# Conditioning stage with a semaphore per weight and its work in order of need, and semaphores zeroed one phase later

### Which function is being tuned?

```python
# c: [16, 256], one conditioning vector per sequence
mod = silu(c) @ W_mod + b_mod            # layer 0: [16, 1536], six shifts, scales and gates
ss1 = c @ film1_w + film1_b              # layer 1: [16, 512], scale and shift of attention
ss2 = c @ film2_w + film2_b              # layer 1: the same for the MLP
ada = silu(c @ ada1_w + ada1_b) @ ada2_w + ada2_b   # layer 2: [16, 1536]
shift = silu(c) @ W_ada.T + b_ada        # layer 3: [16, 256]
# and then, in order, on x [16, 256, 256]:
# layer 0: attention (16 heads of 64), MLP;  layer 1: attention (1 head), MLP
# layer 2: attention (16 heads of 16), MLP;  layer 3: attention (16 heads of 64), experts (8, top 512 tokens each)
```

### What does the change do?

The set-up block goes away: its seven loads are issued at the end of conditioning's loads, and its three fills on GpSimd run beside them. In conditioning each weight has its own semaphore; loads and products are ordered ada1, ada2, rows, W_mod, film, W_ada; the products with W_mod's columns come last; the bias and scale operations on VectorE take two chunks of 128x16 in one operation and write `mod` straight from PSUM. The semaphores of a phase are kept until the phase behind it, where SyncE sets them to zero at the end of its own stream; one block more at the very end zeroes those of the experts.

```diff
-def semaphores(nc, prefix):
-
-    with ExitStack() as ctx:
-        made = []
-
-        def sem(name):
-            made.append(ctx.enter_context(nc.semaphore(f"{prefix}_{name}")))
-            return made[-1]
-
-        yield sem
-        with nc.Block() as block:
-            @block.gpsimd
-            def _(pool):
-                for s in made:
-                    pool.sem_clear(s)
+def semaphores(nc, g, prefix):
+
+    ctx, made = ExitStack(), []
+
+    def sem(name):
+        made.append(ctx.enter_context(nc.semaphore(f"{prefix}_{name}")))
+        return made[-1]
+
+    yield sem
+    g["used_ctx"].close()
+    g["used"], g["used_ctx"] = made, ctx
+
+
+def clear_used(engine, g):
+    for s in g["used"]:
+        engine.sem_clear(s)
 
...
+        first_in, ada1_in, ada2_in, rows_in, mod_in, film_in, w_ada_in = (
+            sem(n) for n in ("first_in", "ada1_in", "ada2_in", "rows_in", "mod_in", "film_in", "w_ada_in"))
+        rest_in, stored, made, silu_done, h_done, h1_done = (sem(n) for n in ("rest_in", "stored", "made", "silu", "h", "h1_done"))
+        ada_done, row_done, film_done, col_done = sem("ada_done"), sem("row_done"), sem("film_done"), sem("col_done")
+        cleared, raw_done, gate_done, gain_done, moved_done, mod_done = (
+            sem(n) for n in ("cleared", "raw_done", "gate_done", "gain_done", "moved_done", "mod_done"))
...
-            sp.dma_start(c_t[:], chunked(t["c_t"])).then_inc(loaded, 16)
-            sp.dma_start(g["cols"][:], t["cols"]).then_inc(loaded, 16)
-            sp.dma_start(rows_b[:], t["rows"].partition_broadcast(B)).then_inc(loaded, 16)
-            for dst, name in ((w_mod, "L0_cond_W_mod"), (film[0], "L1_cond_film1_w"),
-                              (film[1], "L1_cond_film2_w"), (ada1, "L2_cond_ada1_w"),
-                              (ada2, "L2_cond_ada2_w"), (w_ada, "W_ada_t")):
-                sp.dma_start(dst[:], chunked(t[name])).then_inc(loaded, 16)
-            sp.dma_start(g["x"][:], t["x"].rearrange("b (t p) d -> p (b t) d", p=P)).then_inc(x_in, 16)
-            sp.wait_ge(v, 1)
+            sp.dma_start(c_t[:], chunked(t["c_t"])).then_inc(first_in, 16)
+            sp.dma_start(g["cols"][:], t["cols"]).then_inc(first_in, 16)
+            sp.dma_start(ada1[:], chunked(t["L2_cond_ada1_w"])).then_inc(ada1_in, 16)
+            sp.dma_start(ada2[:], chunked(t["L2_cond_ada2_w"])).then_inc(ada2_in, 16)
+            sp.dma_start(rows_b[:], t["rows"].partition_broadcast(B)).then_inc(rows_in, 16)
+            sp.dma_start(w_mod[:], chunked(t["L0_cond_W_mod"])).then_inc(mod_in, 16)
+            for j in range(2):
+                sp.dma_start(film[j][:], chunked(t[f"L1_cond_film{j + 1}_w"])).then_inc(film_in, 16)
+            sp.dma_start(w_ada[:], chunked(t["W_ada_t"])).then_inc(w_ada_in, 16)
+            sp.dma_start(g["x"][:], t["x"].rearrange("b (t p) d -> p (b t) d", p=P)).then_inc(rest_in, 16)
+            for name in ("ident", "hmask", "neg_ident", "head_sel", "pair_sel", "fold"):
+                sp.dma_start(g[name][:], t[name]).then_inc(rest_in, 16)
+            sp.dma_start(g["wg"][:], chunked(t["wg_t"])).then_inc(rest_in, 16)
+            sp.wait_ge(gate_done, 8)
             sp.dma_start(t["gate_rows"].rearrange("g b d -> b g d"), gates[:]).then_inc(stored, 16)
+            sp.wait_ge(rest_in, 16 * 8)
             sp.wait_ge(stored, 16)
-            sp.wait_ge(x_in, 16)
+
+        @block.gpsimd
+        def _(pool):
+            nc.gpsimd.memset(g["ones"][:], 1.0).then_inc(made, 1)
+            nc.gpsimd.memset(g["ones_r"][:].bitcast(F32), 1.0).then_inc(made, 1)
+            nc.gpsimd.memset(g["mhalf"][:], -0.5).then_inc(made, 1)
+            pool.wait_ge(made, 3)
...
-            act.wait_ge(loaded, 16 * 9)
+            act.wait_ge(first_in, 32)
             nc.scalar.activation(silu_c[:], c_t[:], ACT.Silu).then_inc(silu_done, 1)
-            act.wait_ge(mm_done, 2)
+            act.wait_ge(h_done, 1)
...
+            pe.wait_ge(first_in, 32)
+            pe.wait_ge(ada1_in, 16)
+            for j in range(2):
+                last = columns(h_ps, j, ada1, j, c_t)
+            last.then_inc(h_done, 1)
+            pe.wait_ge(ada2_in, 16)
+            pe.wait_ge(h1_done, 2)
+            for n in range(3):
+                row(ada_ps[n][0:B, :], ada2, 512 * n, 512, h1).then_inc(ada_done, 1)
+            pe.wait_ge(mod_in, 16)
             pe.wait_ge(silu_done, 1)
+            row(row_ps[0:B, 0:256], w_mod, 512, 256, silu_c)
+            row(row_ps[0:B, 256:512], w_mod, 1280, 256, silu_c).then_inc(row_done, 1)
+            pe.wait_ge(film_in, 32)
+            for part in range(2):
+                for j in range(4):
+                    last = columns(film_ps, 4 * part + j, film[part], j, c_t)
+            pe.wait_ge(w_ada_in, 16)
+            for j in range(2):
+                last = columns(film_ps, 8 + j, w_ada, j, silu_c)
+            last.then_inc(film_done, 1)
             for j, col in enumerate((0, 1, 2, 3, 6, 7, 8, 9)):
-                columns(ps[0], j, w_mod, col, silu_c)
-            for j in range(4):
-                columns(ps[0], 8 + j, film[0], j, c_t)
-            for j in range(4):
-                columns(ps[0], 12 + j, film[1], j, c_t)
-            for j in range(2):
-                columns(ps[0], 16 + j, w_ada, j, silu_c)
-            row(ps[1], w_mod, 512, 256, silu_c)
-            for k in range(KD):
-                last = nc.tensor.matmul(ps[1][0:B, 256:512], silu_c[:, k, :], w_mod[:, k, 1280:1536],
-                                        start=(k == 0), stop=(k == KD - 1))
-            last.then_inc(mm_done, 1)
-            for j in range(2):
-                last = columns(ps[2], j, ada1, j, c_t)
-            last.then_inc(mm_done, 1)
-            pe.wait_ge(h1_done, 2)
-            pe.wait_ge(memz, 1)
-            for n, bank in enumerate((ps[1], ps[2], ps[3])):
-                last = row(bank, ada2, 512 * n, 512, h1)
-            last.then_inc(mm_done, 1)
+                last = columns(col_ps, j, w_mod, col, silu_c)
+            last.then_inc(col_done, 1)
...
         def _(dve):
-            mod, cols = g["mod"], g["cols"]
-            done = [0]
-            chain = chained
-
-            def step(ins):
-                done[0] += 1
-                ins.then_inc(chain, 1)
-                dve.wait_ge(chain, done[0])
-
-            dve.wait_ge(loaded, 16 * 9)
-            step(nc.vector.memset(mod[:], 0.0))
-            dve.wait_ge(mm_done, 1)
-            step(nc.vector.tensor_copy(colraw[:], ps[0][:, 0:18 * B].rearrange("p (j b) -> p j b", b=B)))
-            nc.vector.tensor_copy(raw[:, 0:512], ps[1][0:B, :]).then_inc(memz, 1)
-            dve.wait_ge(memz, 1)
-
-            def biased(j, bias, plus=0.0):
-                step(nc.vector.tensor_scalar(colraw[:, j, :], colraw[:, j, :], cols[:, bias:bias + 1], plus,
-                                             ALU.add, ALU.add))
-
-            bm = COL_AT["L0_cond_b_mod"]
-            for j, col in enumerate((0, 1, 2, 3, 6, 7, 8, 9)):
-                biased(j, bm + col, 1.0 if j in (2, 3, 6, 7) else 0.0)
-            for part, base in ((0, 8), (1, 12)):
...
-            for half, name, bias in ((0, "L0a", "L0_cond_b_out"), (1, "L0m", "L0_cond_b2")):
...
-            nc.vector.engine_nop().then_inc(v, 1)
+                V.tensor_tensor(gates[:, at, :], row_ps[0:B, 256 * half:256 * half + 256], rows_b[:, r:r + 256], ALU.add)\
+                    .then_inc(gate_done, 1)
+                dve.wait_ge(gate_done, 5 + 2 * half)
+                V.tensor_tensor(gates[:, at + 1, :], gates[:, at, :], rows_b[:, ROW_AT[bias]:ROW_AT[bias] + 256], ALU.mult)\
+                    .then_inc(gate_done, 1)
+
+            dve.wait_ge(first_in, 32)
+            dve.wait_ge(film_done, 1)
+            for n, (name, norm) in enumerate((("L1a", "L1_cond_norm1_w"), ("L1m", "L1_cond_norm2_w"))):
+                bias = f"L1_cond_film{n + 1}_b"
+                V.scalar_tensor_tensor(gain[:, n, :, :], part(film_ps, 4 * n), 1.0, wide(bias), ALU.add, ALU.add).then_inc(gain_done, 1)
+                V.tensor_tensor(shifts(name), part(film_ps, 4 * n + 2), wide(bias, 2), ALU.add).then_inc(mod_done, 1)
+                dve.wait_ge(gain_done, n + 1)
+                V.tensor_tensor(scales(name), gain[:, n, :, :], wide(norm), ALU.mult).then_inc(mod_done, 1)
+            V.tensor_tensor(moved[:], part(film_ps, 8), wide("L3_cond_b_ada"), ALU.add).then_inc(moved_done, 1)
+            V.tensor_copy(scales("L3a"), wide("L3_cond_ln1_g")).then_inc(mod_done, 1)
+            dve.wait_ge(moved_done, 1)
+            V.tensor_tensor(shifts("L3a"), moved[:], wide("L3_cond_ln1_b"), ALU.add).then_inc(mod_done, 1)
+            dve.wait_ge(col_done, 1)
+            for name, j, col in (("L0a", 0, 0), ("L0m", 4, 6)):
+                V.tensor_tensor(shifts(name), part(col_ps, j), wide("L0_cond_b_mod", col), ALU.add).then_inc(mod_done, 1)
```

(132 more changed lines are left out.)

### What does the profiler show before the change?

How to read it: one execution, slowest core, us unless ns; L and a number is a source line. 1 busy time by engine, 2 the same in 40 slices (tenths; PEclk the granted TensorE clock), 3 DMA queues, 4 the chain that set the end, 5 groups by cost and what they waited for, 6 DMA issues and landing times. The chain is left out here.

```text
span 3741.9 us, 71958 instructions
## 1 busy us (share of the span) xinstructions
PE 3219.6 (86%) x26636; PEld 2628.5 (70%) x26636; DVE 2298.1 (61%) x4257; ACT 1712.5 (46%) x3102; POOL 809.2 (22%) x644
## 2 busy tenths in 40 slices
PE   5899999997988877979999699699999999971686
PEld 3677777775977767967777588477777776761576
DVE  3556665655656655657777566566656656637664
ACT  1344444443543324545455354466666666610353
POOL 1211111111111101112232211312212222130453
PEclk8999999998999888989999799799999999965798
DMA  4000000001010000010000000100000000030243
GB/s 146 10 6 6 6 3 6 6 6 32 23 31 0 0 0 24 0 64 0 0 0 0 30 17 23 49 1 0 0 0 0 0 0 0 0 115 2 77 117 66
DMA packets 64848, 80.79 MB, mean 22 GB/s; under 512 B 9730, under 2 KB 56706, under 8 KB 64500
## 3 DMA queue, kind: packets, MB, share of 16 engines
q1 hardware_dynamic: 58628, 71.27, 6.4%
q0 software_dynamic: 6144, 8.52, 1.2%
HBM read 66.93 MB, written 12.85 MB: 21 GB/s over the span
## 5 line engine op out<-in xcount | busy, mean ns | idle before, releaser
L1385 POOL TENSOR_TENSOR L0a_prob<-L0a_prob 128x1024 f32<-128x1024 f32 x48 | 117.1, 2439 | 570.9 <-PE L0a_o L1743 570.9
L1487 ACT ACTIVATE L0a_prob<-L0a_st 128x512 f32<-128x512 f32 x256 | 138.7, 596 | 201.1 <-PE L0a_st L1710 174.4
L1391 POOL TENSOR_TENSOR L3a_shift<-L3a_neg,L3a_mx 128x256 fp32r<-128x256 f32 x128 | 95.8, 749 | 555.9 <-DVE L3a_mx L1968 553.9
L1487 ACT ACTIVATE L3a_prob<-L3a_st 128x512 f32<-128x512 f32 x256 | 138.7, 596 | 128.5 <-PE L3a_st L1710 128.5
L1968 DVE TENSOR_REDUCE L0a_mx<-L0a_s 128x2 f32<-128x512 f32 x256 | 164.4, 684 | 39.3 <-PE L0a_s L1686 37.5
L2286 ACT ACTIVATE L2a_prob<-L2a_st 128x512 f32<-128x512 f32 x256 | 132.2, 603 | 117.6 <-PE L2a_st L2326 117.6
L1958 DVE SCALAR_TENSOR_TENSOR L3a_qk_lo<-L3a_raw,cols_sb,L3a_qk_hi 128x256 fp32r<-128x256 f32 x256 | 156.5, 651 | 36.6 <-ACT L3a_qk_hi L1478 36.6
L1968 DVE TENSOR_REDUCE L3a_mx<-L3a_s 128x2 f32<-128x512 f32 x256 | 163.8, 680 | 18.1 <-PE L3a_s L1686 18.1
L2563 DVE TENSOR_REDUCE L2a_mx<-L2a_s 128x2 fp32r<-128x512 f32 x256 | 163.5, 681 | 15.2 <-PE L2a_s L2326 15.2
L1907 DVE RECIPROCAL L0a_rsum<-L0a_sum 128x256 f32<-128x256 f32 x16 | 28.1, 1758 | 197.7 <-PE L0a_sum L1758 176.1
L1907 DVE RECIPROCAL L3a_rsum<-L3a_sum 128x256 f32<-128x256 f32 x16 | 28.1, 1758 | 174.4 <-PE L3a_sum L1758 155.3
(11 more groups left out here) (633 smaller groups left out, 11846.6 us busy)
## 6 DMA issues: line engine op xcount, KB each, us to landing
moe_stage<-in_moe_w SPq DMA_DIRECT2D x16, 1024.0 KB, 9.0
x_sb<-in_x SPq DMA_DIRECT2D x1, 4096.0 KB, 24.6
L0a_gate<-gate_rows SPq DMA_DIRECT2D x32, 128.0 KB, 3.8
L0m_gate<-gate_rows SPq DMA_DIRECT2D x32, 128.0 KB, 3.8
L2a_gates<-gate_rows SPq DMA_DIRECT2D x2, 2048.0 KB, 12.5
L2m_gate<-gate_rows SPq DMA_DIRECT2D x32, 128.0 KB, 3.8
out_x<-x_sb SPq DMA_DIRECT2D x1, 4096.0 KB, 14.2
token_rows<-x_sb SPq DMA_DIRECT2D x1, 4096.0 KB, 27.7
```

What stands on the lines that cost most here:

```text
L1385: nc.gpsimd.tensor_tensor(both[:, :, :, 0:N], both[:, :, :, 0:N], both[:, :, :, N:2 * N], ALU.add).then_inc(halves_done, 1)
L1391: nc.gpsimd.tensor_tensor(shift[:, u % 4, :, :, :], neg64[:].unsqueeze(1).unsqueeze(1).to_broadcast([P, 2, TT, 64]), mx[:, u % 2, :, :].un ...
L1487: A(prob[:, u % 4, h, :], st_ps[u % 2][h][:], ACT.Exp, scale=64 ** -0.5).then_inc(p_done, 1)
```

### What were the times without the change?

| what | value |
|---|---|
| median of three runs | 3744.56 us |
| the profiled execution: its time, its span | 3743.7 us, 3741.9 us |
| TensorE busy in the span | 3219.6 us (86%) |
| VectorE, ScalarE, GpSimd busy | 2298.1, 1712.5, 809.2 us |

### What was expected?

The prediction took the strictly sequential first 63 us and the zeroing blocks, where every engine stands still, as the places the change acts; 3744.6 - 22 - 28 gave about 3694 us, range 3684 to 3703 us.

### What happened to the run time?

Faster: a run takes 1.5% less time than it did.

The changed kernel takes 3686.35 us (median of four runs, 3681.84 to 3687.16) against 3743.82 us of the kernel before (3736.95 to 3746.08, four runs). The ratio is 0.9847, 95% interval 0.983 to 0.9864: 57.5 us less. The profiled execution took 3681.84 us, with a span of 3680.0 us and a mean granted clock of 0.934.

What follows compares the result with a forecast made beforehand.

Steps and rivals of the forecast that it cites:

- 22 us from conditioning: Conditioning, the first 63 us: earlier loads and overlapped products start the next phase at about 41 us, saving about 22 us.
- 28 us from the zeroing blocks: Between phases: zeroing moves into the next phase's SyncE stream, so blocks of 27.6 us behind seven phases and routing go.
- TensorE's 28.3 us fit in behind the arrivals: Conditioning: TensorE's products follow the weights' arrivals with 5 or 6 us of waits for ada2, ending near 38 us.
- The gates' part runs under later products: Conditioning: the gates' part, done before by VectorE until 59.27 us, runs under later products.
- VectorE ends the stage: End of conditioning: four short VectorE operations and the engines' meeting follow the last product; next phase at about 41 us.
- x near 32 us: Conditioning: the load of x, issued some 6 us earlier, lands near 32 us and hides.
- The blocks go whole: Zeroing blocks behind the seven phases and routing, 27.6 us, vanish entirely; the experts' block stays at about the same price.
- may stay at the higher clock across the shorter gaps: Between phases: TensorE may keep the higher clock across shorter gaps, a few us more saved.
- The way to the other side: TensorE's 3220 us busy: mean clock falling from 0.929 to 0.914 gives back 52 us, 3746 us; slower by over 0.2%: 0.02.

### Why was the prediction right, and which of its sizes were off?

The kernel was forecast to take 3694 us (3684 to 3703) and took 3686.35 us against 3743.82 us. The forecast had two terms, 22 us from conditioning and 28 us from the zeroing blocks. Both mechanisms hold. The size of the first was too small by 7 us in the trace, about what the whole forecast was off (7.7 us); the 28 us of the second lie inside the interval of what its run alone measured. So the number wasn't saved by errors that cancel, but the time came near the low end of the range, and the two steps quoted below missed.

**The main cause.** Two stretches in which the engines mostly waited were shortened, and they add. With the zeroing moved alone the kernel took 3710.2 us, 33.8 us less than 3744.0 us; with the new conditioning alone 3715.77 us, 28.2 us less. The product of the two ratios, 0.9841, agrees with the 0.9847 (0.983 to 0.9864) of the whole change. The 29.3 us of conditioning fall into four parts by the traces. With all weights awaited before the first product the next phase started at 42.94 us instead of 33.94 us: 9.0 us are the overlap of products with loads. That run against the kernel before gives the rest: 3.8 us for weights that land earlier, 6.2 us for a shorter stretch of products (22.1 instead of 28.3 us), and 10.4 us behind the last product (1.0 instead of 11.4 us), where VectorE's many small operations, the store of the gates and a zeroing block of 0.8 us used to stand. The last part is the largest.

**Conditioning: 22 us forecast, 29.3 us by the trace.** The step that failed is "TensorE's 28.3 us fit in behind the arrivals", with a last product near 38 us. It took the busy time of the kernel before as a constant of the work. The products ended at 30.9 us, and a good 6 us of the 7 us of the miss are TensorE's own time: it is busy for 27.8 us in conditioning before and for 21.5 us after, with the same 100 matmuls. Here are rows of the kernel before (start, duration, engine, line, operation), and one of the changed kernel:

```profile
23.59 7.01 PE L122 MATMUL c_ps<-c_silu,c_wmod 128*128 128x16 f32 x32 [23.59 <-ACT c_silu L112]
...
30.44 6.99 PE L122 MATMUL c_ps<-c_t,c_film 128*128 128x16 f32 x32
...
47.55 0.15 PEld L128 LDWEIGHTS c_ps<-c_ada,c_h 128*16 128x16 f32 x1 [0.70 <-issue]
48.28 0.10 PEld L128 LDWEIGHTS c_ps<-c_ada,c_h 128*16 128x16 f32 x1 [0.58 <-issue]
48.71 0.10 PEld L128 LDWEIGHTS c_ps<-c_ada,c_h 128*16 128x16 f32 x1 [0.33 <-issue]
```

```profile
19.63 3.75 PE L136 MATMUL c_film_ps<-c_c_t,c_film 128*128 128x16 f32 x32
```

And TensorE by stretches in the changed kernel (start and end, length, busy time and matmuls, granted clock, share of the DMA engines, GB/s):

```profile
12.00:14.00 2.00, 2.00 (x4) 1.00 0.97 393
14.00:16.00 2.00, 2.00 (x6) 1.00 1.00 386
...
20.00:22.00 2.00, 2.00 (x21) 1.00 1.10 348
22.00:24.00 2.00, 2.00 (x20) 1.00 1.10 348
24.00:26.00 2.00, 2.00 (x13) 0.58 1.10 348
26.00:28.00 2.00, 2.00 (x12) 0.50 1.10 349
```

The granted clock falls to 0.50 (1.2 GHz) in the stretch from 24 to 26 us; its mean of 0.58 puts the fall at about 24.3 us. But up to the first change the column reads 1.00 even where the durations show the lower level: 11 or 12 products of 128x16 in 2 us are the lower level, 20 or 21 the higher (2.4 GHz). Read with the durations, the level rises near 14 us, while the 512-column products run that began at 11.27 us, and stays up for the row and film products, so 32 film products take 3.75 us instead of 7.0 us. In the kernel before, the 512-column products came last, from 45.01 us, the level rose at about 48 us, and all products ahead of them, from 23.6 us on, ran at the lower level. The rise was in the trace before the change: the weight loads of the wide products come every 0.85 us there and from 48.28 us on every 0.43 us, and the 12 products took 6.87 us there, too little for 12 at the early 0.85 us. The prediction read the mean and not the two speeds in it. With the 16-column products put first again the film products took 6.99 us, TensorE's busy time went back to 26.9 us, and the next phase started 8.6 us later.

**"The gates' part runs under later products", and VectorE ends the stage.** The gates' values were ready at 21.7 us, under the products, as forecast. The end of the stage was not VectorE's: it was done at 31.4 us, and SyncE was the last to arrive, with the store of the gates, which landed at 33.5 us. So the load of x, which landed at 30.8 us, didn't hide wholly: the store had been issued behind it. With the constants loaded ahead of x the store was issued at 21.9 us instead of 29.8 us and still landed only at 34.0 us, behind x at 33.7 us; with nothing ahead of it, in the kernel before, it took 2.7 us. The Trainium skill states in "DMA: Bandwidth & Descriptors", section "Queues, rings and completion order", that on each DMA engine descriptors are consumed in ring order; both stores landed behind the load that was issued ahead of them, which agrees.

**Starts and waits.** Products from about 5 us, 5 or 6 us of waiting for ada2 and x near 32 us were forecast; 4.47 us, 4.93 us and 30.8 us were measured. These steps held.

**The zeroing: 28 us forecast, 33.8 us measured, with an interval of 27 to 37 us.** "The blocks go whole" holds. SyncE was done zeroing each phase's semaphores at least 10 us before the next phase ended, and those of the experts took 2.3 us at the end as before. Whether there is a surplus over the blocks isn't shown. Five traces have the zeroing moved (alone, in the whole change, and in the three runs that changed the order or the waits of conditioning besides); in them the eight phases give 27.3 to 32.8 us against 27.6 us of blocks. With the blocks kept and only conditioning changed, the same phases gave 1.7 us, and single ones moved by up to 2.1 us either way.

In routing the five traces agree better: four gave 2.9 to 3.1 us and one 2.3 us, for a block of 1.8 us. TensorE by stretches at its start, first before the change, then after it, then with the blocks kept and only conditioning changed:

```profile
3315.00:3317.00 2.00, 0.46 (x2) 0.50 0.23 66
3317.00:3319.00 2.00, 2.00 (x12) 0.50 0.66 203
3319.00:3321.00 2.00, 2.00 (x12) 0.50 1.04 347
```

```profile
3256.00:3258.00 2.00, 0.55 (x5) 1.00 0.25 69
3258.00:3260.00 2.00, 2.00 (x19) 1.00 0.67 212
3260.00:3262.00 2.00, 2.00 (x20) 1.00 1.04 347
```

```profile
3289.70:3291.70 2.00, 2.00 (x12) 0.50 0.66 205
3291.70:3293.70 2.00, 2.00 (x19) 0.93 1.04 346
3293.70:3295.70 2.00, 2.00 (x21) 1.00 1.04 348
```

With 5.7 us less between L3a and routing, TensorE comes into routing at the higher level and keeps it until about 3263.6 us; its busy time in routing falls from 62.5 to 57.1 us. That is the upside that the prediction named ("may stay at the higher clock across the shorter gaps") and left out of its sum. But with the block kept TensorE came in at the lower level, rose to the higher one about 2 us later and was busy for only 56.1 us, and routing still took 0.9 us less than before. So some 6 us less of TensorE's time went with about 1 us less of this phase whether the block stood there or not, and the shorter gap is one way to the higher level, not the only one.

**The way to the other side** was a fall of the mean granted clock from 0.929 to 0.914. It went to 0.932 to 0.934 in the four runs.

### What carries over to other kernels?

Look for stretches in which one engine works and all others wait for it. Here the blocks that zeroed 355 semaphores took 27.6 us of 3744 us, and moving that upkeep into the stream of an engine that idles later gave all of it back. Look also at what one engine does alone behind the last product: that was the largest single part of conditioning's gain, 10.4 us of 29.3 us. When products are reordered, don't carry their busy time over from the old trace: look for two speeds within one group, and see what ran ahead of the faster one. And when a stage gets short, ask what is in the DMA queue ahead of its last store.

### What did the runs show of the hardware?

- In the kernel before, TensorE was busy without a gap from 23.6 to 42.5 us, for 15.5 us of it with products of 16 columns (7.0 us for 32) and then with eight of 256 columns, all at the lower level; the level rose at about 48 us, while the 512-column products ran. In the changed kernel it fell at about 24.3 us, with TensorE busy in every stretch, after the products of 256 columns had ended at 19.7 us and while products of 16 columns ran. The run that awaited all weights showed the same: 3.75 us for 32 film products, then 6.48 us for the next 32, and a clock of 0.50 from 36 us. The Trainium skill says in "TensorE: Matmul & The Clock Gate", section "What's actually happening", that the default state is throttled and that activity releases it. The rises seen here, while wide products ran, agree with that; the 18.9 us of the kernel before, busy throughout and all at the lower level, show no release.
- The same products didn't always meet the same clock. Routing began with the lower level in the kernel before and in the run with only conditioning changed; in the first it read 0.50 over the next 28 us, in the second it rose to the higher level after about 2 us. What made the difference stays open.
- In these traces the granted clock reads 1.00 until its first change, whatever the durations say (11 or 12 products of 128x16 in 2 us there, against 20 or 21 at the higher level). Before such a change go by the durations.
- Zeroing one semaphore, one after the other, cost about 0.075 us on GpSimd (73 in 5.4 us) and mostly less on SyncE: 0.056 us behind L3a (73 in 4.1 us), 0.07 us in the block at the end (33 in 2.3 us).
- With the load of x (4 MB) and the weights ahead of it in the queue, SyncE stood for 18.73 us on the issue of a single load of 64 KB, and the issue of the store behind it waited too.
